# Start of a graph-attention kernel: three more dummy products, two steps of the first unit exchanged, and the tiles that TensorE reads laid at multiples of 512 bytes

## The chip, the cores and the metric

One Trainium2 chip, all 8 cores, each with 16 of the 128 graphs and no traffic between cores. The time is the device time in microseconds of the slowest core.

## The reference

For each graph b, x[b] is 128 nodes by 384 features (float32), adj[b] is 128 by 128 of zeros and ones. Two layers, then a residual and a norm:

```python
for l in range(2):
    m_left, m_right = h @ W_left[l].T, h @ W_right[l].T
    u_left, u_right = h @ m_left^T / sqrt(384), h @ m_right^T / sqrt(384)
    u = u_left * (upper triangle and diagonal of adj) + u_right * (upper triangle, transposed)
    e = exp(u) * adj
    attention = e / (sum(e, axis=2) + 1e-10)
    ctx = attention @ (h @ W_lin[l].T + b_lin[l])
    h = relu(layer_norm(ctx) * ln_a[l] + ln_b[l])
out = layernorm(x + h)
```

## The kernel before

A core takes its 16 graphs as 4 quads of 4. One quad in one layer is a **unit**; there are 8 units in the order (layer, quad) (0,0) (0,1) (0,2) (1,0) (0,3) (1,1) (1,2) (1,3), so that one unit's end runs beside the next one's products. All engines' programs are written out by hand in this order, with semaphores between them.

Every float32 product is made of three fp32r products: each operand is split into a high part (ScalarE copies it to fp32r, `..._hi`) and a low part (VectorE or GpSimd subtracts, `..._lo`), and TensorE adds high x high, high x low and low x high in PSUM (`three_passes`, L442 to L444 in the profile). Before each product the stationary operand is loaded (PEld rows).

Per unit TensorE does, with the features in three chunks of 128 (h is held transposed, `[128, 3, 512]`):

- `sides(u, k)`, k = 0 to 5: W_left and W_right times h. Stationary: 128 columns of `ws`; moving: 512 columns of `h` (256 in the last unit, which is done in 12 half groups). Three chunks by three passes, 9 products a group. Each result is split into `g_hi` and `g_lo`.
- `linear(u, b)`, b = 0 to 3: stationary 128 columns of `h`, moving 384 columns of `wl`. Result plus bias goes to `lin_hi`, `lin_lo`.
- `scores(u, b)`: stationary 128 columns of `h`, moving 256 columns of `g`. VectorE picks left or right and masks, ScalarE takes the exponential, and p is split into `p_hi`, `p_lo`.
- `context(u, b)`: stationary `p`, moving `lin` (384 columns and two more, of which one holds ones and gives the row sum). It is put between the groups of the next unit.

Counted over a core: 378 products of 512 columns and 108 of 256 for sides, 288 of 384 for linear, 288 of 256 for scores, 96 of 384 or 386 for context, and two for a bias.

The start: TensorE first multiplies a zeroed bf16 tile `warm` with itself (`keep_warm(WARM_UP)`, 512 columns each, L458). Meanwhile the SP queue loads chunks 0, 1, 2 of the first quad's h, then weight blocks 2 to 5, and ScalarE's queue loads weight blocks 0 and 1. ScalarE splits weight block 0, h chunk 0, h chunk 1, weight block 1, h chunk 2, then block 2; VectorE follows in the same order with the low parts. TensorE's first two groups of unit 0 are interleaved by chunk, `first_sides(k, c)` for group k and chunk c: (0,0), one dummy product, (0,1), (1,0), (1,1), (0,2), (1,2). Each is three products (L487 to L498). From `sides(0, 2)` on, the ordinary loop runs; its first product is the first one on L442.

The tiles lie in SBUF one after the other in the order in which they are allocated.

Of the kernel before, what the change touches and what calls it, by code (L numbers as in the profile page):

```python
# [25 lines left out]
P = 128  # L26
QB = 4


def gnn_attention_resnorm_kernel(nc, x_nat, x0_t, x_t, adj_pair, w0_blocks, w1_side, w_lin_t, rows, cols, out):  # L30
    fp32, fp32r, bf16, i32 = mybir.dt.float32, mybir.dt.float32r, mybir.dt.bfloat16, mybir.dt.int32
    ALU, ACT = mybir.AluOpType, mybir.ActivationFunctionType

    B, S, H = x_nat.shape
    L = w_lin_t.shape[0]
    NQ = B // QB
    HC = H // P
    QS = QB * S
    NG = 2 * HC
    RING = 4  # L40
    BW = 32
    NB = P // BW
    HX = H + 2
    NM = 3
    WARM_UP, WARM_BETWEEN = 10, 1
    assert S == P and L == 2 and B % QB == 0 and NQ >= 4 and H % P == 0 and QS == 512

    INV_TEMPER = float(1.0 / np.float32(np.sqrt(H)))
# [16 lines left out]
    def quad(u):  # L65
        return UNITS[u][1]

    def is_unit(u, l=None):
        return 0 <= u < NU and (l is None or layer(u) == l)
# [71 lines left out]
    with ctx:  # L141
        def sb(name, shape, dt=fp32):
            return ctx.enter_context(nc.sbuf_tensor(name, shape, dt))
# [2 lines left out]
            return ctx.enter_context(nc.semaphore(name))  # L146


        ws_hi = sb("ws_hi", [P, L, 2, HC, H], fp32r)
        ws_lo = sb("ws_lo", [P, L, 2, HC, H], fp32r)  # L150
        wl_hi = sb("wl_hi", [P, L, HC, H], fp32r)
        wl_lo = sb("wl_lo", [P, L, HC, H], fp32r)


        row_tab = sb("row_tab", [P, 4, H])
        b_lin = [row_tab[:, 0, :], row_tab[:, 1, :]]
        a_row, b_row = row_tab[:, 2, :], row_tab[:, 3, :]
        col_tab = sb("col_tab", [P, 2, HC])
        use_right = sb("use_right", [P, QB, S], i32)
        exponents = sb("exponents", [P, 2, QB])  # L160
        warm = sb("warm", [P, 512], bf16)


        bias_hi, bias_lo = sb("bias_hi", [P, H], fp32r), sb("bias_lo", [P, H], fp32r)
        row_mean = sb("row_mean", [P, S], fp32r)


        def pair(name, shape, dt=fp32):
            return [sb(f"{name}{n}", shape, dt) for n in range(2)]

        h32 = pair("h32_", [P, HC, QS])
        h_hi, h_lo = pair("h_hi", [P, HC, QS], fp32r), pair("h_lo", [P, HC, QS], fp32r)
        lin_hi, lin_lo = pair("lin_hi", [P, QB, HX], fp32r), pair("lin_lo", [P, QB, H], fp32r)
        p_hi, p_lo = pair("p_hi", [P, QB, S], fp32r), pair("p_lo", [P, QB, S], fp32r)
        y = pair("y", [P, QB, HX])
        stat, mv = pair("stat", [P, QB, 6]), pair("mv", [P, QB, 2])
        sd, eps_s, den, k_ln = (pair(n, [P, QB]) for n in ("sd", "eps_s", "den", "k_ln"))
# [1 line left out]
        stat_o, mv_o = pair("stat_o", [P, QB, 9]), pair("mv_o", [P, QB, 2])  # L179
        rstd_o, nb_o = (pair(n, [P, QB]) for n in ("rstd_o", "nb_o"))  # L180
        nb_ln = pair("nb_ln", [P, QB])


        g_hi = sb("g_hi", [P, HC, QB, 2 * S], fp32r)
        g_lo = sb("g_lo", [P, HC, QB, 2 * S], fp32r)
        lin32 = sb("lin32", [P, QB, H])
        masks = [sb(f"masks{n}", [P, 2, QS]) for n in range(NM)]
        adj_nat = sb("adj_nat", [P, QS])
        z_t = sb("z_t", [P, NB, HC, QB, BW])
        x_res = sb("x_res", [P, QB, H])  # L190

        ps_r = ctx.enter_context(nc.psum_tensor("ps_r", [P, RING, QB, S], fp32))
        ps_u = ctx.enter_context(nc.psum_tensor("ps_u", [P, QB, 2 * S], fp32))
# [2 lines left out]
        def group_bank(u, k, bs):  # L196
            return ps_r[:, ring_place(u, "g", k) % RING, bs.start:bs.stop, :]
# [20 lines left out]
        def ctx_bank(b):  # L218
            return ps_c[:, b % 2, :]
# [80 lines left out]
        def soft_count(u, i):  # L300

            return u + i + 1
# [32 lines left out]
        def wait_h_lo(eng, u, c):  # L335

            if u == 0:
                eng.wait_ge(h0_lo_done, c + 1)
            else:
                eng.wait_ge(h_lo_done, HC * (u - 1) + c + 1)  # L340
# [4 lines left out]
        def _(sp):  # L345
# [10 lines left out]
            def load_x(u):  # L356
                if u >= 2:

                    sp.wait_ge(h_hi_done, HC * (u - 1))
                    wait_h_lo(sp, u - 2, HC - 1)  # L360
                sp.dma_start(h32[u % 2][:, :, :].rearrange("p c n -> p (c n)"), x_t[quad(u), :, :]).then_inc(xt_loaded[quad(u)], 16)

            def load_masks(q):
                if q >= 1:
                    sp.wait_ge(mask_done, q)
                if q >= NM:
                    sp.wait_ge(p_full_done, UNIT_OF[1, q - NM] + 1)
                sp.dma_start(masks[q % NM][:, 1, :], adj_pair[q, :, 1, :]).then_inc(adj_loaded, 16)
                sp.dma_start(adj_nat[:, :], adj_pair[q, :, 0, :]).then_inc(adj_loaded, 16)
# [41 lines left out]
            for u in range(NU):  # L411
# [4 lines left out]
                if is_unit(u + 2, 0):  # L416
                    load_x(u + 2)
                if is_unit(u + 2, 0) and quad(u + 2) < NM:
                    load_masks(quad(u + 2))
                if is_unit(u - 1, 0):  # L420
                    move_blocks(u - 1)
                if is_unit(u + 1, 0) and quad(u + 1) >= NM:
                    load_masks(quad(u + 1))
# [16 lines left out]
        def _(pe):  # L440
# [15 lines left out]
            def keep_warm(times):  # L456
                for _ in range(times):
                    pe.matmul(ps_c[:, 0, :], warm[:, 0:P], warm[:, :], start=True, stop=True)  # L458
# [20 lines left out]
            def first_sides(k, c):  # L479

                o, ms = group_bank(0, k, range(QB)), slice(k * P, (k + 1) * P)
                w = ws_hi[:, 0, 0, c, ms], ws_lo[:, 0, 0, c, ms]
                if c == 0:
                    pe.wait_ge(w_hi_done, k + 1)
                if k == 0:
                    pe.wait_ge(h_hi_done, c + 1)
                pe.matmul(o, w[0], h_hi[0][:, c, :], start=c == 0, stop=False)  # L487
                if k == 0:
                    if c == 0:
                        pe.wait_ge(w_lo_done, 1)  # L490
                    pe.matmul(o, w[1], h_hi[0][:, c, :], start=False, stop=False)
                    wait_h_lo(pe, 0, c)
                    last = pe.matmul(o, w[0], h_lo[0][:, c, :], start=False, stop=c == HC - 1)
                else:
                    pe.matmul(o, w[0], h_lo[0][:, c, :], start=False, stop=False)
                    if c == 0:
                        pe.wait_ge(w_lo_done, 2)
                    last = pe.matmul(o, w[1], h_hi[0][:, c, :], start=False, stop=c == HC - 1)  # L498
                if c == HC - 1:
                    last.then_inc(g_done, 1)  # L500
# [31 lines left out]
            def context(u, b):  # L532

                s = u % 2
                if u == 0 and b == 0:
                    pe.wait_ge(pads_done, 1)
                part = soft_count(u, soft_part_of(u, b))
                if u == LAST and b >= 2:
                    pe.wait_ge(act_z_done, path_count(u, b - 2, True))
                elif QB * u + b >= 2:  # L540
                    pe.wait_ge(y_done, QB * u + b - 1)
                o, ps, lins = ctx_bank(b)[:, 0:HX], (p_hi[s][:, b, :], p_lo[s][:, b, :]), (lin_hi[s][:, b, :], lin_lo[s][:, b, :])
                if (u, b) != (LAST - 1, 0) and u < LAST:
                    pe.wait_ge(p_lo_done, part)
                    pe.wait_ge(lin_lo_done, QB * u + b + 1)
                    pe.matmul(o, ps[0], lins[0], start=True, stop=False)  # L546
                    pe.matmul(o[:, 0:H], ps[0], lins[1], start=False, stop=False)  # L547
                    pe.matmul(o, ps[1], lins[0], start=False, stop=True).then_inc(ctx_done, 1)  # L548
                else:

                    pe.wait_ge(p_hi_done, part)
                    pe.wait_ge(lin_hi_done, QB * u + b + 1)
                    pe.matmul(o, ps[0], lins[0], start=True, stop=False)
                    if u == LAST and b >= 2:
                        pe.wait_ge(lin_lo_last_done, b - 1)
                    else:
                        pe.wait_ge(lin_lo_done, QB * u + b + 1)
                    pe.matmul(o[:, 0:H], ps[0], lins[1], start=False, stop=False)
                    pe.wait_ge(p_lo_done, part)
                    pe.matmul(o, ps[1], lins[0], start=False, stop=True).then_inc(ctx_done, 1)  # L560
# [4 lines left out]

            first_sides(0, 0)
            keep_warm(WARM_BETWEEN)
            first_sides(0, 1)
            first_sides(1, 0)
            first_sides(1, 1)  # L570
            first_sides(0, 2)
            first_sides(1, 2)
# [48 lines left out]
        def _(act):  # L621
# [113 lines left out]
            sides0_high(0)  # L735
            for c in range(HC):
                h_high(0, c)
                if c == 1:
                    sides0_high(1)
            for j in range(FIRST, HC):  # L740
                sides0_high(j)
# [76 lines left out]
        def _(dve):  # L818
# [198 lines left out]
            for n in range(2):  # L1017
                nc.vector.memset(lin_hi[n][:, :, H:H + 1].bitcast(fp32), 1.0)
                last = nc.vector.memset(lin_hi[n][:, :, H + 1:HX].bitcast(fp32), 0.0)
            last.then_inc(pads_done, 1)  # L1020

            sides0_low(0)
            for c in range(HC):
                h_low_first(c)
                if c == 1:
                    sides0_low(1)
            for j in range(FIRST, HC):
                sides0_low(j)
# [310 lines left out]
```

## Time and profile before

| | us |
|---|---|
| median of 3 runs | 223.57 |
| the three runs | 223.35, 223.57, 248.23 |
| the profiled execution | 223.7 |
| its span on the slowest core, core 4 | 221.6 |
| spans of the eight cores | 219.8 to 221.6 |
| TensorE busy on core 4 | 208.8 (94%) |
| VectorE / ScalarE / GpSimd busy | 159.6 / 112.1 / 105.8 |

The span runs from a core's first to its last instruction; the profiled execution's time holds 2.1 us more than the longest span. A timeline row is start, duration, engine, line, operation, output <- inputs, stationary and moving sizes; what stands in brackets is the idle time of the engine before it and who ended it. A matmul's duration reaches past the start of the next one, so the cost of a product in a stream is the distance between two starts.

### The profile page before, as it was taken

What the parts mean: (1) busy time and instruction counts of PE and PEld (TensorE: products, weight loads), DVE (VectorE), ACT (ScalarE), POOL (GpSimd) and SP (SyncE); (2) the same over time, 40 slices, a digit from 0 to 9 for tenths busy, and PEclk for the clock granted to TensorE, in tenths of its full rate; (3) what the DMA queues carried; (4) which work ended last, traced back from release to release, by engine and by line L of the source; (5) the groups of instructions that cost most, each with busy time, mean ns of one, the idle gap of its engine ahead of it and who ended that gap; (6) DMA issues with size and microseconds to landing.
All of it is one profiled execution on the core that took longest, in us unless ns stands there. A gap on an engine that the chain in (4) does not pass through costs nothing.

```text
span 221.6 us, 3323 instructions; the slowest of 8 cores (219.8 to 221.6 us)
## 1 busy us (share of the span) xinstructions
PE 208.8 (94%) x1171; PEld 186.3 (84%) x1171; DVE 159.6 (72%) x357; ACT 112.1 (51%) x208; POOL 105.8 (48%) x117
## 2 busy tenths in 40 slices
PE   7899999999999999999999999999999999999920
PEld 2588998899888998899888997899888998999910
DVE  0657765469643886469689974759679986999994
ACT  2557544540548325540578218780468227762761
POOL 2008447253273713263239691264139754397931
PEclk9999999999999999999999999999999999999995
DMA  5996950200134003340223000900130035120033
GB/s 146 280 308 215 282 169 0 95 4 0 49 77 163 1 4 79 71 133 0 53 67 121 1 0 13 271 2 0 47 78 21 0 82 207 57 88 0 0 142 142
DMA packets 11264, 19.22 MB, mean 87 GB/s; under 512 B 1776, under 2 KB 8816, under 8 KB 11248
## 3 DMA queue, kind: packets, MB, share of 16 engines
q1 hardware_dynamic: 10960, 18.62, 27.7%
q10 hardware_dynamic: 288, 0.39, 0.6%
q8 instruction: 9, 0.15, 0.3%
q14 instruction: 7, 0.06, 0.1%
HBM read 12.72 MB, written 3.15 MB: 72 GB/s over the span
## 4 chain that ended last, share of the span: by engine, by line
PE 77%; DVE 13%; issue 3%; ACT 2%; DMA 2%; POOLq 0%; POOL 0%; DVEq 0%; ACTq 0%
PE ps_r L444 18%; PE ps_r L442 18%; PE ps_r L443 18%; PE ps_u L442 4%; PE ps_u L443 4%; PE ps_u L444 4%; PE ps_c L546 2%; DMA z_t<-w_blocks 2%; PE ps_c L548 2%; PE ps_c L547 2%; DVE stat_o L989 2%; DVE y L981 1%; DVE y L967 1%; DVE lin L853 1%; PE ps_r L487 1%
## 5 line engine op out<-in xcount | busy, mean ns | idle before, releaser
L842 DVE TENSOR_TENSOR g_lo<-ps_r,g_hi 128x512 fp32r<-128x512 f32 (+1 forms) x54 | 33.5, 628 | 33.9 <-ACT g_hi L662 33.8
L444 PE MATMUL ps_r<-h_hi,ws_lo 128*128 128x512 f32 (+1 forms) x156 | 57.2, 367 | 0.0
L442 PE MATMUL ps_r<-h_hi,ws_hi 128*128 128x512 f32 (+1 forms) x156 | 57.1, 366 | 0.0
L443 PE MATMUL ps_r<-h_lo,ws_hi 128*128 128x512 f32 (+1 forms) x156 | 56.9, 365 | 0.0
L1189 POOL TENSOR_TENSOR lin_lo<-lin,lin_hi 128x384 fp32r<-128x384 f32 x30 | 29.1, 982 | 51.6 <-ACT lin_hi L672 51.6
L662 ACT ACTIVATE g_hi<-ps_r 128x512 fp32r<-128x512 f32 (+1 forms) x54 | 29.2, 547 | 28.3 <-PE ps_r L444 25.1
L1184 POOL TENSOR_TENSOR h_lo<-h,h_hi 128x512 fp32r<-128x512 f32 x21 | 29.3, 1406 | 21.0 <-ACT h_hi L631 21.0
L444 PEld LDWEIGHTS ps_r<-h_hi,ws_lo 128*128 128x128 f32 x156 | 29.3, 188 | 5.0
L672 ACT ACTIVATE lin_hi<-lin 128x384 fp32r<-128x384 f32 x31 | 15.5, 523 | 35.7 <-DVE lin L853 35.7
L443 PEld LDWEIGHTS ps_r<-h_lo,ws_hi 128*128 128x128 f32 x156 | 29.3, 188 | 4.2
L442 PEld LDWEIGHTS ps_r<-h_hi,ws_hi 128*128 128x128 f32 x156 | 29.3, 188 | 3.9
L442 PE MATMUL ps_r<-wl_hi,h_hi 128*128 128x384 f32 x96 | 32.3, 337 | 0.0
L444 PE MATMUL ps_r<-wl_hi,h_lo 128*128 128x384 f32 x96 | 32.2, 336 | 0.0
L443 PE MATMUL ps_r<-wl_lo,h_hi 128*128 128x384 f32 x96 | 32.2, 336 | 0.0
L442 PE MATMUL ps_u<-g_hi,h_hi 128*128 128x256 f32 x96 | 26.8, 280 | 0.0
L443 PE MATMUL ps_u<-g_lo,h_hi 128*128 128x256 f32 x96 | 26.6, 277 | 0.0
L444 PE MATMUL ps_u<-g_hi,h_lo 128*128 128x256 f32 x96 | 26.5, 276 | 0.0
L442 PEld LDWEIGHTS ps_u<-g_hi,h_hi 128*128 128x128 f32 x96 | 18.0, 188 | 0.4 <-DVE g_lo L842 0.4
L442 PEld LDWEIGHTS ps_r<-wl_hi,h_hi 128*128 128x128 f32 x96 | 18.0, 188 | 0.4 <-DVE wl_lo L834 0.3
L443 PEld LDWEIGHTS ps_r<-wl_lo,h_hi 128*128 128x128 f32 x96 | 18.0, 188 | 0.1
L444 PEld LDWEIGHTS ps_u<-g_hi,h_lo 128*128 128x128 f32 x96 | 18.0, 188 | 0.0
L443 PEld LDWEIGHTS ps_u<-g_lo,h_hi 128*128 128x128 f32 x96 | 18.0, 188 | 0.0
(103 smaller groups left out, 355.8 us busy)
## 6 DMA issues: line engine op xcount, KB each, us to landing
h<-z_t SPq DMA_DIRECT2D x64, 48.0 KB, 1.9
h<-x_t SPq DMA_DIRECT2D x3, 768.0 KB, 8.3
x_res<-x_nat SPq DMA_DIRECT2D x3, 768.0 KB, 6.9
out<-y SPq DMA_DIRECT2D x2, 768.0 KB, 4.2
y<-w_lin_t SPq DMA_DIRECT2D x2, 576.0 KB, 7.4
masks<-adj_pair SPq DMA_DIRECT2D x4, 256.0 KB, 3.7
adj_nat<-adj_pair SPq DMA_DIRECT2D x4, 256.0 KB, 5.3
h<-x_t SPq DMA_DIRECT2D x3, 256.0 KB, 5.6
```

The source lines that it names most:

```text
L442: pe.matmul(out_ap, a_hi, b_hi, start=first, stop=False)
L443: pe.matmul(out_ap, a_hi, b_lo, start=False, stop=False)
L444: return pe.matmul(out_ap, a_lo, b_hi, start=False, stop=last)
L546: pe.matmul(o, ps[0], lins[0], start=True, stop=False)
L547: pe.matmul(o[:, 0:H], ps[0], lins[1], start=False, stop=False)
L548: pe.matmul(o, ps[1], lins[0], start=False, stop=True).then_inc(ctx_done, 1)
L662: nc.scalar.activation(g_hi[:, m, bs.start:bs.stop, side * S:(side + 1) * S], group_bank(u, k, bs), ACT.Copy).then_inc(g_hi_done, 1)
L672: nc.scalar.activation(lin_hi[u % 2][:, b, 0:H], lin_sum(u, b), ACT.Copy).then_inc(lin_hi_done, 1)
L842: nc.vector.tensor_tensor(g_lo[at], group_bank(u, k, bs), g_hi[at].bitcast(fp32), ALU.subtract).then_inc(g_lo_done, 1)
L989: nc.vector.bn_stats(stat_o[u % 2][:, b, 0:6], y[u % 2][:, b, 0:H]).then_inc(stats_o_done, 1)
L1184: nc.gpsimd.tensor_tensor(split_chunk(h_lo, u, c), h32_chunk(u, c), split_chunk(h_hi, u, c).bitcast(fp32), ALU.subtract).then_inc(h_lo_don ...
L1189: nc.gpsimd.tensor_tensor(lin_lo[u % 2][:, b, :], lin32[:, b, :], lin_hi[u % 2][:, b, 0:H].bitcast(fp32), ALU.subtract).then_inc(lin_lo_do ...
```

## The change

1. `WARM_UP` is 13 in place of 10.
2. In unit 0, TensorE does group 1 chunk 0 before group 0 chunk 1, and ScalarE and VectorE split weight block 1 behind h chunk 0 in place of behind h chunk 1.
3. The order of allocation changes, and `spare` puts unused tiles in between, so that `ws`, `wl`, `h`, `p`, `lin_lo` and `lin_hi` begin at multiples of 512 bytes and `g` 192 bytes past one. A row of `lin_hi` has 400 elements (`HS`) in place of 386; the products still read 386 of them. The tiles that TensorE doesn't read are allocated last.

```diff
+    HS = 400
-    WARM_UP, WARM_BETWEEN = 10, 1
+    WARM_UP, WARM_BETWEEN = 13, 1
+    START = dict(ws=0, wl=0, h=0, p=0, g=192, lin_hi=0, lin_lo=0)
...
+        SBUF_BASE = 16512
+        used = [SBUF_BASE]
+
+        def spare(name, start):
+            gap = (start - used[0]) % 512
+            if gap:
+                sb(name, [P, gap // 4])
+            used[0] = start
+
+        spare("spare_ws", START["ws"])
         ws_hi = sb("ws_hi", [P, L, 2, HC, H], fp32r)
         ws_lo = sb("ws_lo", [P, L, 2, HC, H], fp32r)
+        spare("spare_wl", START["wl"])
         wl_hi = sb("wl_hi", [P, L, HC, H], fp32r)
         wl_lo = sb("wl_lo", [P, L, HC, H], fp32r)
+        spare("spare_h", START["h"])
         row_tab = sb("row_tab", [P, 4, H])
-        col_tab = sb("col_tab", [P, 2, HC])
-        use_right = sb("use_right", [P, QB, S], i32)
-        exponents = sb("exponents", [P, 2, QB])
-        warm = sb("warm", [P, 512], bf16)
-        bias_hi, bias_lo = sb("bias_hi", [P, H], fp32r), sb("bias_lo", [P, H], fp32r)
-        row_mean = sb("row_mean", [P, S], fp32r)
         h32 = pair("h32_", [P, HC, QS])
         h_hi, h_lo = pair("h_hi", [P, HC, QS], fp32r), pair("h_lo", [P, HC, QS], fp32r)
-        lin_hi, lin_lo = pair("lin_hi", [P, QB, HX], fp32r), pair("lin_lo", [P, QB, H], fp32r)
+        spare("spare_p", START["p"])
         p_hi, p_lo = pair("p_hi", [P, QB, S], fp32r), pair("p_lo", [P, QB, S], fp32r)
-        y = pair("y", [P, QB, HX])
...
+        spare("spare_g", START["g"])
         g_hi = sb("g_hi", [P, HC, QB, 2 * S], fp32r)
         g_lo = sb("g_lo", [P, HC, QB, 2 * S], fp32r)
+        spare("spare_lin_lo", START["lin_lo"])
+        lin_lo = pair("lin_lo", [P, QB, H], fp32r)
+        spare("spare_lin_hi", START["lin_hi"])
+        lin_hi = pair("lin_hi", [P, QB, HS], fp32r)
...
-lins = (lin_hi[s][:, b, :], lin_lo[s][:, b, :])
+lins = (lin_hi[s][:, b, 0:HX], lin_lo[s][:, b, :])
...
             first_sides(0, 0)
             keep_warm(WARM_BETWEEN)
+            first_sides(1, 0)
             first_sides(0, 1)
-            first_sides(1, 0)
             first_sides(1, 1)
...
             sides0_high(0)
             for c in range(HC):
                 h_high(0, c)
-                if c == 1:
+                if c == 0:
                     sides0_high(1)
...
             sides0_low(0)
             for c in range(HC):
                 h_low_first(c)
-                if c == 1:
+                if c == 0:
                     sides0_low(1)
```

## Rows read from the trace of the kernel before

**Rows 1.** The page: granted clock (tenths, 40 slices) and the chain by engine.

```profile
PEclk9999999999999999999999999999999999999995
...
PE 77%; DVE 13%; issue 3%; ACT 2%; DMA 2%; POOLq 0%; POOL 0%; DVEq 0%; ACTq 0%
```

**Rows 2.** The list of cores: span and mean granted clock.

```profile
core 0: 219.8 us, clock 0.986
...
core 3: 220.5 us, clock 0.986
...
core 4: 221.6 us, clock 0.986
```

**Rows 3.** Timeline of TensorE, core 4: start, us, instruction, idle before.

```profile
1.26 4.45 PE L458 MATMUL ps_c<-warm 128*128 128x512 bf16 x10 [1.26 <-DVE warm L1014]
...
6.74 0.76 PE L487 MATMUL ps_r<-h_hi,ws_hi 128*128 128x512 f32 x1 [1.04 <-ACT h_hi L631]
...
10.62 0.39 PE L498 MATMUL ps_r<-h_hi,ws_lo 128*128 128x512 f32 x1
...
12.91 0.39 PE L442 MATMUL ps_r<-h_hi,ws_hi 128*128 128x512 f32 x1
```

**Rows 4.** Timeline of TensorE, core 0 (first three) and core 3 (last).

```profile
1.25 4.34 PE L458 MATMUL ps_c<-warm 128*128 128x512 bf16 x10 [1.25 <-DVE warm L1014]
...
5.43 0.47 PE L487 MATMUL ps_r<-h_hi,ws_hi 128*128 128x512 f32 x1
...
11.13 0.39 PE L442 MATMUL ps_r<-h_hi,ws_hi 128*128 128x512 f32 x1
...
11.83 0.39 PE L442 MATMUL ps_r<-h_hi,ws_hi 128*128 128x512 f32 x1
```

**Rows 5.** Timelines of ScalarE and VectorE: core 4 (first), core 3 (the others).

```profile
7.41 0.51 ACT L649 ACTIVATE ws_hi<-z_t 128x384 fp32r<-128x384 f32 x1
...
7.33 0.63 ACT L631 ACTIVATE h_hi<-h 128x512 fp32r<-128x512 f32 x1 [1.24 <-DMA h<-x_t]
...
7.97 0.52 ACT L649 ACTIVATE ws_hi<-z_t 128x384 fp32r<-128x384 f32 x1
...
8.60 0.55 DVE L828 TENSOR_TENSOR ws_lo<-z_t,ws_hi 128x384 fp32r<-128x384 f32 x1
```

**Rows 6.** Timeline of TensorE, core 4: ends of four unbroken streams.

```profile
20.92 0.40 PE L444 MATMUL ps_r<-h_hi,ws_lo 128*128 128x512 f32 x1
...
24.41 0.28 PE L442 MATMUL ps_u<-g_hi,h_hi 128*128 128x256 f32 x1
...
28.38 0.28 PE L444 MATMUL ps_u<-g_hi,h_lo 128*128 128x256 f32 x1
...
28.49 0.33 PE L442 MATMUL ps_r<-wl_hi,h_hi 128*128 128x384 f32 x1
...
31.43 0.34 PE L444 MATMUL ps_r<-wl_hi,h_lo 128*128 128x384 f32 x1
...
181.86 0.28 PE L442 MATMUL ps_r<-h_hi,ws_hi 128*128 128x256 f32 x1
...
183.86 0.28 PE L444 MATMUL ps_r<-h_hi,ws_lo 128*128 128x256 f32 x1
```

**Rows 7.** Timeline of TensorE, core 0: first and last product of scores, unit 0.

```profile
22.55 0.28 PE L442 MATMUL ps_u<-g_hi,h_hi 128*128 128x256 f32 x1
...
26.67 0.28 PE L444 MATMUL ps_u<-g_hi,h_lo 128*128 128x256 f32 x1
```

**Rows 8.** Timeline of TensorE, core 4: two products of one context.

```profile
35.91 0.33 PE L547 MATMUL ps_c<-lin_lo,p_hi 128*128 128x384 f32 x1
...
36.08 0.34 PE L548 MATMUL ps_c<-lin_hi,p_lo 128*128 128x386 f32 x1
```

**Rows 9.** Timeline of TensorE, core 4: unit 6, scores, chunk 1 to 2.

```profile
174.94 0.28 PE L444 MATMUL ps_u<-g_hi,h_lo 128*128 128x256 f32 x1
...
175.22 0.39 PE L442 MATMUL ps_u<-g_hi,h_hi 128*128 128x256 f32 x1
```

More of the change, by code:

```diff
@@ L172, in gnn_attention_resnorm_kernel @@
         h_hi, h_lo = pair("h_hi", [P, HC, QS], fp32r), pair("h_lo", [P, HC, QS], fp32r)
-        lin_hi, lin_lo = pair("lin_hi", [P, QB, HX], fp32r), pair("lin_lo", [P, QB, H], fp32r)
+        spare("spare_p", START["p"])
         p_hi, p_lo = pair("p_hi", [P, QB, S], fp32r), pair("p_lo", [P, QB, S], fp32r)
+        spare("spare_g", START["g"])
+        g_hi = sb("g_hi", [P, HC, QB, 2 * S], fp32r)
+        g_lo = sb("g_lo", [P, HC, QB, 2 * S], fp32r)
+        spare("spare_lin_lo", START["lin_lo"])
+        lin_lo = pair("lin_lo", [P, QB, H], fp32r)
+        spare("spare_lin_hi", START["lin_hi"])
+        lin_hi = pair("lin_hi", [P, QB, HS], fp32r)
+        lin32 = sb("lin32", [P, QB, H])
+        masks = [sb(f"masks{n}", [P, 2, QS]) for n in range(NM)]
+        adj_nat = sb("adj_nat", [P, QS])
+        z_t = sb("z_t", [P, NB, HC, QB, BW])
+        x_res = sb("x_res", [P, QB, H])
+        use_right = sb("use_right", [P, QB, S], i32)
+        warm = sb("warm", [P, 512], bf16)
+        bias_hi, bias_lo = sb("bias_hi", [P, H], fp32r), sb("bias_lo", [P, H], fp32r)
+        row_mean = sb("row_mean", [P, S], fp32r)
         y = pair("y", [P, QB, HX])
@@ L181, in gnn_attention_resnorm_kernel @@
         nb_ln = pair("nb_ln", [P, QB])
[L184 to L190, printed above, removed]
+        col_tab = sb("col_tab", [P, 2, HC])
+        exponents = sb("exponents", [P, 2, QB])
         ps_r = ctx.enter_context(nc.psum_tensor("ps_r", [P, RING, QB, S], fp32))
@@ L541, in context @@
                     pe.wait_ge(y_done, QB * u + b - 1)
-                o, ps, lins = ctx_bank(b)[:, 0:HX], (p_hi[s][:, b, :], p_lo[s][:, b, :]), (lin_hi[s][:, b, :], lin_lo[s][:, b, :])
+                o, ps, lins = ctx_bank(b)[:, 0:HX], (p_hi[s][:, b, :], p_lo[s][:, b, :]), (lin_hi[s][:, b, 0:HX], lin_lo[s][:, b, :])
                 if (u, b) != (LAST - 1, 0) and u < LAST:
```

## The prediction

> **What bounds the kernel now.** I read the chain of waits first. TensorE holds 77% of it, VectorE 13% [rows 1]. No other engine has a share of its own that matters before the tail of the last unit. Second, the list of cores beside TensorE's timeline of each. Core 4 is the slowest, cores 0 and 3 end earlier [rows 2]. The first product of `sides(0, 2)` (the first on L442) starts at 12.91 us in core 4 [rows 3], at 11.13 in core 0 and at 11.83 in core 3 [rows 4]. Span less that start is 208.69, 208.67 and 208.67 us. So everything behind this product takes the same 208.7 us in every core, and what a core gains or loses ahead of it arrives at its end unchanged. That splits the change: the first 13 us, and the spacing of the 1,142 products from there on.
>
> **Part one, the start.** In core 4 the ten dummy products are 0.427 us apart ((4.45 - 0.63) / 9 = 0.424), the lower clock, 1.2 GHz. TensorE then idles 1.04 us, begins the first real product at 6.74, and runs on as slowly: nine steps in 3.88 us to 10.62, 0.43 each. The ten steps from there to 12.91 take 0.229 us each, the higher level, 2.4 GHz [rows 3]. The page's line of granted clock shows nine tenths or more from its first slice [rows 1], so here the level is read from the spacing alone. In core 0 the dummy products took 4.34 us and led straight into the first real one at 5.43, which lasts 0.47 us against core 4's 0.76: the clock had risen [rows 4]. What separates the two is that core 4's TensorE had gone idle before it had risen.
>
> Thirteen dummy products at 0.427 us end at 1.26 + 5.55 = 6.81, against the 6.74 at which core 4's data was ready. The gap is filled, the added cost is 0.07 us, and I expect the higher clock from about there on. In a core where the clock rises early the three extra ones are shorter and end before 6.8; they are hidden under the wait described next.
>
> The order: TensorE now does group 1 chunk 0 where it waited for chunk 1 of h. For that ScalarE splits the weights of group 1 ahead of h's chunk 1. In core 3 h's chunk landed first (its split starts at 7.33) and the weights were split at 7.97, their low part at 8.60 [rows 5]. So the new order waits for the later transfer. The SP and ScalarE DMA issues are not moved. In core 3 the low part now starts at 7.97 + 0.56 = 8.53, TensorE's third product of group 1 about 0.60 us later at 9.13, and `sides(0, 2)` 13 steps of 0.229 behind that: 12.11 us, 0.28 later than now. h's chunk 1 is split 0.43 us behind the weights, at 8.40, its low part is usable near 9.8, and the three products put in front cover 0.69 of that; nothing waits longer. In core 4 the weights' split started at 7.41 at the latest [rows 5]; by the same sum `sides(0, 2)` starts at 11.3 to 11.6, 1.3 to 1.6 us earlier. The slowest core is then one like core 3: 12.1 + 208.7 = 220.8 against 221.6. **Start: -0.8 us** on the slowest core; bounds -1.4 (all cores like core 4's new 11.4) and +0.3 (clock gain absent where it isn't needed, late weights everywhere).
>
> **Part two, where the tiles lie.** I worked the addresses out from the order and sizes of the allocations, each start rounded up to 32 bytes. Past a multiple of 512 bytes now: ws and wl 128, h 192, p 256, lin_hi 192 and 224 with rows of 1,544 bytes, lin_lo 256, g 384. After: all 0, g 192, lin_hi's rows 1,600 bytes. Moving operand less stationary operand, now: sides +64, linear -64, scores +192, context 0 for lin_lo and about -64 to 0 for lin_hi. After: 0 for sides, linear and the first row of context, and again +192 for scores. So absolute places move for all, the relative place only for the first three kinds.
>
> What the spacing says [rows 6]: sides of 512 columns (20.92 - 12.91) / 35 = 0.229 us; linear, 384 columns, (31.43 - 28.49) / 17 = 0.173; scores, 256 columns, (28.38 - 24.41) / 35 = 0.1134; sides of 256 columns in the last unit (183.86 - 181.86) / 17 = 0.1176. Half of the low-clock 0.427 is 0.213 for 512 columns, thus 0.160 for 384 and 0.107 for 256. The excess is 16, 13, 7 and 11 ns. The last two have the same shape and differ by 4 ns; they differ in relative place (+192 against +64), which speaks for an effect. Against it: core 0's scores, same addresses, go at (26.67 - 22.55) / 35 = 0.1177 [rows 7], so timing alone can move a stream by as much. For a relative place of 0 the nearest row is lin_lo's product in context, 384 columns: 36.08 - 35.91 = 0.17 [rows 8], no better than linear's 0.173.
>
> Bounds. Gain: all excess gone from the 378 sides of 512, 108 of 256, 288 linear and 96 context products, 6.0 + 1.2 + 3.7 + 1.4 = 12.3 us. Loss: the streams fall into the slower of the spacings seen, 4 ns on 288 scores and as much on each of the 870 others, 4.6 us. I take -2 ns on each of the 870, half of the 4 ns between the two shapes of 256 columns, because that pair is the nearest comparison of places: **-1.7 us**. Scores keep their relative place: nothing. The other engines' reads and writes keep their shapes, and none of them is late for TensorE except as follows.
>
> What is late next: in unit 6 the scores' chunk 2 starts 0.28 us behind the product before, where 0.12 is usual [rows 9], and 0.22 us passes to the next; it waits for VectorE's last g_lo. Unit 4 is alike. If TensorE's products shrink, this wait grows by what the 24 products ahead of it saved, 24 x 2 = 0.05 us a unit for my value: nothing. At the full gain of 12.3 it would be some 0.4 us a unit, 1 to 2 us in all.
>
> The Trainium skill, "TensorE: Matmul & The Clock Gate", Step-by-step, says that the moving operand and the next weights come through two independent SBUF read ports, so that loading weights doesn't take bandwidth from the running product. By it the places can't matter, and part two would be nothing. The rows show 13 to 16 ns that neither clock nor columns explain, but not whose they are, so the rule stands as a rival below.
>
> **Sum.** The profiled run has 223.7 us for a span of 221.6, so 2.1 us lie around it; the median of the runs, 223.57, is 0.1 below. 223.7 - 0.8 - 1.7 = **221.2 us**.
>
> **Rivals.**
> 1. Places do nothing. For: core 0's scores change by 4 ns with no address changed [rows 7]; the 0.17 us at relative 0 [rows 8]. Against: the two kinds of 256 columns. 223.7 - 0.8 = 222.9 us. By the Trainium skill's page named above it would be this one.
> 2. Relative 0 takes away a large part of the excess, say half of 12.3 us, less 0.5 given back to the waits of [rows 9]: 223.7 - 0.8 - 5.7 = 217.2 us. For: the excess is there in every stream and nothing on the other engines goes with it. Against: the one row at relative 0.
> 3. Slower: two operands that start at the same offset meet at the start of every product, and sides, linear and context settle at the slower spacing. At 4 ns on 870 products and 4 on scores it costs 4.6 us: 223.7 - 0.8 + 4.6 = 227.5 us. It decides from the point where it outweighs the start, 1 ns a product. For: linear at -64 and sides at +64 both lie near each other and have the larger excess, scores at +192 the smallest. Against: lin_lo at 0 isn't slower.
> 4. The dummies don't raise core 4's clock: it stays low until about 10, three dummy products more, `sides(0, 2)` at about 12.8, start gain 0.1: with my value for the places 221.9 us.
>
> **How the numbers follow.** Forecast 0.46, rival 1 0.22, rival 2 0.20, rival 3 0.07, rival 4 0.05. The measurement tells about 2% from no change, 4.5 us, so faster means below 219.1. That is most of rival 2 and the forecast's own lower edge: 0.20. Slower, above 228.0, is the far end of rival 3: 0.03. The rest is 0.77. The range reaches from 217.0, which takes in rival 2's middle, to 223.9, which takes in rival 1 with a late weight transfer; beyond lie 0.1 on the low side and 0.07 on the high.
>
> **What would show it.** In every core the dummy products end at 0.22 us spacing or lead without idle time into the first real one, and no real product is 0.43 us apart. ScalarE's second weights' split comes ahead of h's chunk 1, and `sides(0, 2)` starts between 11.2 and 12.2 in all cores. Span less that start is the second part by itself: 207.0 for my value, 208.7 for rival 1, under 204 for rival 2, over 210 for rival 3. Spacing: sides 0.227, linear 0.171, scores unchanged at 0.113. The prediction is wrong if the spacing of any kind moves by over 5 ns, or if cores still differ by over 1.5 us.

## The result, and the profile after

The changed kernel takes **222.72 us** (median of 22 runs, 222.22 to 223.89) against 223.62 for the kernel before in the same rounds. The ratio is 0.9969, 95% interval 0.9956 to 0.9981: 0.7 us (0.4 to 1.0) faster. That is a real gain, but a small one. I had forecast 221.2, which is 2.4 us of gain. The time lies in the range given; the gain is about a third of the forecast. A few executions of any of these kernels take about 248 us, at a lower granted clock (0.81) in some cores; ratios and means here leave them out.

The page of the changed kernel, granted clock and the chain by engine (they answer to [rows 1]):

```profile
PEclk9999999999999999999999999999999999999995
...
PE 76%; DVE 14%; issue 4%; DMA 3%; ACT 2%; POOLq 0%; POOL 0%; ACTq 0%; DVEq 0%
```

The list of cores ([rows 2]):

```profile
core 0: 220.8 us, clock 0.987
core 1: 219.9 us, clock 0.984
core 2: 219.0 us, clock 0.981
core 3: 219.9 us, clock 0.981
core 4: 220.3 us, clock 0.983
core 5: 220.5 us, clock 0.986
core 6: 220.2 us, clock 0.981
core 7: 220.1 us, clock 0.988
```

TensorE still holds three quarters of the chain, and core 0 is now the slowest, where core 4 was. Core 4's start on TensorE (it answers to [rows 3]; L472 is the dummy product, L501 to L512 are the first groups, L456 begins `sides(0, 2)`):

```profile
1.26 4.70 PE L472 MATMUL ps_c<-warm 128*128 128x512 bf16 x13 [1.26 <-DVE warm L1028]
5.61 0.58 PE L501 MATMUL ps_r<-h_hi,ws_hi 128*128 128x512 f32 x1
...
7.55 0.50 PE L501 MATMUL ps_r<-h_hi,ws_hi 128*128 128x512 f32 x1 [0.65 <-ACT ws_hi L663]
...
11.22 0.39 PE L456 MATMUL ps_r<-h_hi,ws_hi 128*128 128x512 f32 x1
```

Here the data came earlier and the dummies were at the higher level sooner: thirteen took 4.70 us. Core 0 is the case to look at, first TensorE, then ScalarE:

```profile
1.26 5.72 PE L472 MATMUL ps_c<-warm 128*128 128x512 bf16 x13 [1.26 <-DVE warm L1028]
6.42 0.80 PE L501 MATMUL ps_r<-h_hi,ws_hi 128*128 128x512 f32 x1
7.06 0.40 PE L505 MATMUL ps_r<-h_hi,ws_lo 128*128 128x512 f32 x1
7.29 0.40 PE L507 MATMUL ps_r<-h_lo,ws_hi 128*128 128x512 f32 x1
7.53 0.39 PE L472 MATMUL ps_c<-warm 128*128 128x512 bf16 x1
8.97 0.50 PE L501 MATMUL ps_r<-h_hi,ws_hi 128*128 128x512 f32 x1 [1.04 <-ACT ws_hi L663]
...
12.66 0.39 PE L456 MATMUL ps_r<-h_hi,ws_hi 128*128 128x512 f32 x1
```

```profile
4.59 0.61 ACT L645 ACTIVATE h_hi<-h 128x512 fp32r<-128x512 f32 x1
8.39 0.52 ACT L663 ACTIVATE ws_hi<-z_t 128x384 fp32r<-128x384 f32 x1 [3.19 <-DMA z_t<-w_blocks]
8.82 1.14 ACT L645 ACTIVATE h_hi<-h 128x512 fp32r<-128x512 f32 x2
```

The thirteen dummies are 0.424 us apart here and lead into the first real product; the products from 7.06 on are 0.23 apart, the higher level. So the dummies did their part. Then TensorE idles 1.04 us for the split of weight block 1: its transfer landed at 8.37 us in the raw records, chunk 1 of h at 6.99. The old order could have worked on that chunk. `sides(0, 2)` starts at 12.66.

Span less that start is 220.8 - 12.66 = 208.14 us against 208.67 in the same core before: half a microsecond less behind this product. The streams of core 0 (they answer to [rows 6]): first and last product of sides, linear and scores in unit 0, and of sides with 256 columns in the last unit.

```profile
12.66 0.39 PE L456 MATMUL ps_r<-h_hi,ws_hi 128*128 128x512 f32 x1
...
20.59 0.39 PE L458 MATMUL ps_r<-h_hi,ws_lo 128*128 128x512 f32 x1
...
23.96 0.28 PE L456 MATMUL ps_u<-g_hi,h_hi 128*128 128x256 f32 x1
...
27.93 0.28 PE L458 MATMUL ps_u<-g_hi,h_lo 128*128 128x256 f32 x1
28.04 0.34 PE L456 MATMUL ps_r<-wl_hi,h_hi 128*128 128x384 f32 x1
...
31.00 0.33 PE L458 MATMUL ps_r<-wl_hi,h_lo 128*128 128x384 f32 x1
...
181.08 0.28 PE L456 MATMUL ps_r<-h_hi,ws_hi 128*128 128x256 f32 x1
...
183.10 0.28 PE L458 MATMUL ps_r<-h_hi,ws_lo 128*128 128x256 f32 x1
```

Against core 4 before [rows 6]: sides (20.59 - 12.66) / 35 = 0.2266 us, was 0.229; scores (27.93 - 23.96) / 35 = 0.1134, unchanged, though 0.0043 less than in core 0 before [rows 7]; linear (31.00 - 28.04) / 17 = 0.174, was 0.173; sides of 256 columns (183.10 - 181.08) / 17 = 0.119, was 0.118. One stream is faster, one equal, two are slower.

Cores 4 and 5 don't follow. Core 4 ends at 220.3 though it began `sides(0, 2)` at 11.22: 209.1 us behind it, 0.9 us more than core 0; core 5 has 208.9. The last products of `sides(3, 1)` and the context behind them in core 4:

```profile
83.13 0.39 PE L458 MATMUL ps_r<-h_hi,ws_lo 128*128 128x512 f32 x1
84.13 0.41 PE L560 MATMUL ps_c<-lin_hi,p_hi 128*128 128x386 f32 x1 [0.61 <-issue]
```

"Issue" means that the profile shows nothing that was waited for; one step earlier it does. ScalarE of core 4, and then of core 1, at `relu_affine`:

```profile
67.87 0.82 ACT L652 ACTIVATE h<-h,col_tab 128x512 f32<-128x512 f32 x1 [2.88 <-DMA h<-z_t]
```

```profile
66.21 0.81 ACT L652 ACTIVATE h<-h,col_tab 128x512 f32<-128x512 f32 x1 [0.76 <-DMA h<-z_t]
```

ScalarE waits 2.88 us in place of 0.76 for the block move, and carries the lateness along its queue to the high part of p, for which VectorE waits before it makes the low part. VectorE of core 4 and of core 1, 1.66 us apart as the two starts of ScalarE are:

```profile
83.34 0.69 DVE L905 TENSOR_TENSOR p_lo<-ps_u,p_hi 128x512 fp32r<-128x512 f32 x1 [0.79 <-ACT p_hi L704]
```

```profile
81.68 0.69 DVE L905 TENSOR_TENSOR p_lo<-ps_u,p_hi 128x512 fp32r<-128x512 f32 x1 [0.79 <-ACT p_hi L704]
```

The context needs this low part, which ends at 84.03, and starts at 84.13.

### The profile page after: what moved, and what is told of

The parts are those of the page before. It is cut to its first block, busy times and chain, and to the rows that moved or that the text cites. A ratio compares the mean times of both kernels' runs of the same rounds, so it can differ in the third digit from the quotient of the medians.

```text
span 220.8 us, 3329 instructions; the slowest of 8 cores (219.0 to 220.8 us)
## 1 busy us (share of the span) xinstructions
PE 207.9 (94%) x1174; PEld 185.7 (84%) x1174; DVE 161.0 (73%) x357; ACT 111.5 (50%) x208; POOL 110.2 (50%) x117
## 4 chain that ended last, share of the span: by engine, by line
PE 76%; DVE 14%; issue 4%; DMA 3%; ACT 2%; POOLq 0%; POOL 0%; ACTq 0%; DVEq 0%
PE ps_r L457 18%; PE ps_r L458 18%; PE ps_r L456 18%; PE ps_u L456 4%; PE ps_u L457 4%; PE ps_u L458 4%; DMA z_t<-w_blocks 3%; PE ps_c L560 2%; PE ps_c L562 2%; PE ps_c L561 2%; DVE stat_o L1003 2%; DVE y L995 2%; DVE y L981 1%; DVE lin L867 1%; DVE y L973 1%
## 5 line engine op out<-in xcount | busy, mean ns | idle before, releaser
L456 PE MATMUL ps_r<-h_hi,ws_hi 128*128 128x512 f32 (+1 forms) x156 | 56.9, 365 | 0.0
L1203 POOL TENSOR_TENSOR lin_lo<-lin,lin_hi 128x384 fp32r<-128x384 f32 x30 | 32.5, 1097 | 48.4 <-ACT lin_hi L686 48.4
L456 PEld LDWEIGHTS ps_r<-h_hi,ws_hi 128*128 128x128 f32 x156 | 29.4, 188 | 4.0
L456 PE MATMUL ps_r<-wl_hi,h_hi 128*128 128x384 f32 x96 | 32.1, 335 | 0.0
L456 PE MATMUL ps_u<-g_hi,h_hi 128*128 128x256 f32 x96 | 26.8, 279 | 0.1
L456 PEld LDWEIGHTS ps_u<-g_hi,h_hi 128*128 128x128 f32 x96 | 18.0, 188 | 0.6 <-DVE g_lo L856 0.5
L456 PEld LDWEIGHTS ps_r<-wl_hi,h_hi 128*128 128x128 f32 x96 | 18.0, 188 | 0.1
```

Of the source, the lines that this page charges most:

```text
L456: pe.matmul(out_ap, a_hi, b_hi, start=first, stop=False)
L1203: nc.gpsimd.tensor_tensor(lin_lo[u % 2][:, b, :], lin32[:, b, :], lin_hi[u % 2][:, b, 0:H].bitcast(fp32), ALU.subtract).then_inc(lin_lo_do ...
```

## The experiments

All four stand against the kernel before, in five rounds of the same session on one chip, 12 runs each. They separate the three parts of the change: each alone, and the exchange once more by leaving it out.

**Dummies alone.**

```diff
-    WARM_UP, WARM_BETWEEN = 10, 1
+    WARM_UP, WARM_BETWEEN = 13, 1
```

> The kernel before with 13 dummy products in place of 10, nothing else. Theory A (dummies and places each give something, the exchange costs in cores where weight block 1 lands late): no core shows products of 0.43 us after the dummies, sides(0, 2) starts by 11.9 us in every core where the kernel before has 12.91 in core 4, the median is 0.5 to 0.9 us under the kernel before, and span less that start stays at 208.7. Rival B (the whole gain of the change, 0.7 us, is the placement's): median within 0.2 us of the kernel before. Rival C (three dummies more delay the first real product where the data was ready early): 0.1 to 0.6 us slower.

Measured: 222.74 us against 223.63, ratio 0.9965 (0.9942 to 0.9988): 0.8 us faster, 0.3 to 1.3. `sides(0, 2)` starts between 11.14 and 12.02 us in the eight cores. The latest is core 5:

```profile
1.26 4.45 PE L458 MATMUL ps_c<-warm 128*128 128x512 bf16 x13 [1.26 <-DVE warm L1014]
6.65 0.47 PE L487 MATMUL ps_r<-h_hi,ws_hi 128*128 128x512 f32 x1 [0.94 <-ACT h_hi L631]
...
12.02 0.39 PE L442 MATMUL ps_r<-h_hi,ws_hi 128*128 128x512 f32 x1
```

TensorE idles 0.94 us, nearly as long as core 4 before [rows 3], and yet the first real product lasts 0.47 and not 0.76: thirteen products in 4.45 us, so the clock was up before the idle time. It rose behind the eighth dummy, which ten would have reached too. Core 1 shows what the three more do:

```profile
1.26 5.34 PE L458 MATMUL ps_c<-warm 128*128 128x512 bf16 x13 [1.26 <-DVE warm L1014]
6.37 0.47 PE L487 MATMUL ps_r<-h_hi,ws_hi 128*128 128x512 f32 x1
```

Its first twelve dummies start 0.40 to 0.43 us apart, the thirteenth 0.30 behind, and no idle time follows. Of the 24 core traces with thirteen dummies (this run, the changed kernel and the change without the exchange), 14 have the first ten all at the lower clock; none has a real product at the lower clock behind the first. Of the 24 with ten dummies (the kernel before, the exchange alone and the placement alone), 19 have all ten at the lower clock, and seven have such products; in five of these `sides(0, 2)` starts only at 12.6 to 12.9. Theory A holds in the main, B and C fall. Two of A's signs were a little off: the latest start is 12.02, not 11.9, and span less that start is 208.4 to 208.7 in six cores, 209.1 and 209.5 in two. This one line gives as much as the whole change.

**The exchange alone.**

```diff
             first_sides(0, 0)
             keep_warm(WARM_BETWEEN)
+            first_sides(1, 0)
             first_sides(0, 1)
-            first_sides(1, 0)
...
-                if c == 1:
+                if c == 0:
                     sides0_high(1)
```

(and the same for `sides0_low(1)`)

> The kernel before with group 1 chunk 0 of unit 0 ahead of group 0 chunk 1, ten dummy products. Theory A: sides(0, 2) starts later than with the old order wherever weight block 1 lands after chunk 1 of h (0.3 us, up to 1 us where it lands 1 us or more later), and a core with the low clock after ten dummies keeps it; median 0 to 0.5 us above the kernel before. Rival B (the exchange fills the wait for chunk 1 of h and is itself the gain of the start): 0.4 to 0.8 us under the kernel before.

Measured: 224.03 us, ratio 1.0022 (1.0001 to 1.0043): 0.5 us slower, barely beyond the uncertainty. Rival B, that the exchange is the gain, falls. Core 4:

```profile
1.26 4.45 PE L458 MATMUL ps_c<-warm 128*128 128x512 bf16 x10 [1.26 <-DVE warm L1014]
6.46 0.77 PE L487 MATMUL ps_r<-h_hi,ws_hi 128*128 128x512 f32 x1 [0.76 <-ACT h_hi L631]
7.03 0.63 PE L491 MATMUL ps_r<-h_hi,ws_lo 128*128 128x512 f32 x1
...
12.82 0.39 PE L442 MATMUL ps_r<-h_hi,ws_hi 128*128 128x512 f32 x1
```

The start at the lower clock is back, as in core 4 before, and so is the late `sides(0, 2)`: with ten dummies the order doesn't touch what makes the slowest core. Theory A's median fits, its sign doesn't: in the profiled execution `sides(0, 2)` starts on average at 11.81 us in the eight cores, at 11.83 in the kernel before. So why it is slower this execution doesn't show.

**The placement alone.**

```diff
+    HS = 400
+    START = dict(ws=0, wl=0, h=0, p=0, g=192, lin_hi=0, lin_lo=0)
...
+        spare("spare_ws", START["ws"])
```

(and the rest of the allocation as in the change; ten dummies, the old order)

> The kernel before with the placement alone: tiles at multiples of 512 bytes, g 192 past, ten dummy products, the old order. Theory A, from the trace of the changed kernel: span less the start of sides(0, 2) is 208.2 to 208.3 us in most cores in place of 208.7, median 0.3 to 0.5 us under the kernel before. Rival B (the places do nothing, the 0.45 us come from the start's other timing): span less that start 208.7, median within 0.15 us. Rival C (the placement also delays a block move, as in cores 4 and 5 of the changed kernel): over 209 in one or two cores, median 0.2 us above to 0.3 under.

Measured: 223.87 us, ratio 1.0012 (0.9991 to 1.0032): no change. Yet TensorE's streams are those of the changed kernel, 226.7 ns for sides in unit 0, and span less the start of `sides(0, 2)` is 208.16 to 208.26 us in five of the cores. The kernel before has 208.4 to 208.7. So the cores that no late transfer touches (undisturbed cores from here on) have their 0.2 to 0.5 us, and the slowest core doesn't. The slowest is core 5 with 221.5 us, this time the one with the lower clock:

```profile
1.26 4.45 PE L472 MATMUL ps_c<-warm 128*128 128x512 bf16 x10 [1.26 <-DVE warm L1028]
7.07 0.77 PE L501 MATMUL ps_r<-h_hi,ws_hi 128*128 128x512 f32 x1 [1.37 <-ACT h_hi L645]
...
12.85 0.39 PE L456 MATMUL ps_r<-h_hi,ws_hi 128*128 128x512 f32 x1
...
20.78 0.39 PE L458 MATMUL ps_r<-h_hi,ws_lo 128*128 128x512 f32 x1
21.33 0.44 PE L456 MATMUL ps_r<-wl_hi,h_hi 128*128 128x384 f32 x1 [0.16 <-DVE wl_lo L848]
```

Sides end at 20.78, and the first linear product comes 0.55 us later where 0.23 is usual: `wl_lo` isn't split yet. This wait takes 0.3 us. It isn't the placement's own: in core 4 before the same step is 21.18 - 20.92 = 0.26, but with the exchange alone, at the old places, it is 0.49 in core 4 and 0.47 in core 6. What the placement gained before that point in this core (35 steps of 2.3 ns) only makes the wait longer. Theory A's spacing is right, its time is wrong. Rival C's late block move is there, in core 2, with 208.7 behind `sides(0, 2)` and not over 209.

**The change without the exchange.**

```diff
# against the changed kernel
-            first_sides(1, 0)
             first_sides(0, 1)
+            first_sides(1, 0)
...
-                if c == 0:
+                if c == 1:
                     sides0_high(1)
```

> The changed kernel without the exchange: 13 dummy products, the placement, the old order of groups. Theory A (the exchange costs): median 1.0 to 1.3 us under the kernel before, so 0.3 to 0.6 under the changed kernel; sides(0, 2) starts by 11.9 in all cores. Rival B (the exchange is neutral): 0.7 us under the kernel before, as the changed kernel. Rival C (the exchange pays): 0.2 to 0.5 us under the kernel before.

Measured: 222.84 us, ratio 0.9969 (0.9947 to 0.9992), the same as the changed kernel. `sides(0, 2)` starts at 11.96 us at the latest, near theory A's 11.9, but the median isn't 0.3 us below the changed kernel; rival B, that the exchange is neutral beside thirteen dummies, fits. The intervals are about 0.5 us wide on each side, so neither a cost of 0.3 nor rival C's small gain is excluded.

**All runs together.** The slowest core is the largest of eight numbers; their mean shows small effects better. Mean span of a core over the runs, the mean over the runs of the slowest core's span, and from the profiled execution the latest start of `sides(0, 2)`. The means in the third column are uncertain by some 0.05 us, those in the fourth by 0.1 to 0.2:

```
kernel                    runs   mean core   slowest   latest start
before                      34      220.30    221.53          12.91
dummies                     12      220.02    220.68          12.02
exchange                    12      220.62    221.96          12.82
placement                   12      220.14    221.75          12.85
dummies + placement         10      219.84    220.67          11.96
all three (the change)      22      219.97    220.67          12.66
```

Three more dummies take 0.85 us off the slowest core by themselves (221.53 to 220.68), 1.1 beside the placement (221.75 to 220.67), and 0.3 off the mean core both times. The placement takes 0.16 off the mean core by itself and 0.18 beside the dummies (220.02 to 219.84), and nothing off the slowest. The exchange adds 0.32 to the mean core by itself (220.30 to 220.62), and 0.13 beside the other two (219.84 to 219.97), which is little more than the uncertainty. So beside the dummies the placement and the exchange about cancel.

**The late block move.** It isn't the change's: the dummies alone and the exchange alone, with the old places, have it too. Of the first move's 256 completions (16 DMAs with 16 each) in the raw records, the last comes 0.00 to 0.14 us behind the 255th in 39 of the 48 core traces, and 1.4 to 2.05 us behind it in nine:

```
kernel                 cores with a late last completion, first move
before                 none
dummies                6 (1.71 us), 7 (1.54)
exchange               0 (1.40), 1 (2.05)
placement              2 (1.58)
dummies + placement    4 (1.51), 6 (1.65)
all three              4 (1.40), 5 (1.67)
```

Span less the start of `sides(0, 2)` is 0.3 to 1.1 us more in these nine than in the median of the other cores of the same kernel. With dummies alone such a core is the slowest, core 6 with 221.0 us. ScalarE and TensorE of it:

```profile
68.72 0.82 ACT L638 ACTIVATE h<-h,col_tab 128x512 f32<-128x512 f32 x1 [2.91 <-DMA h<-z_t]
```

```profile
83.98 0.40 PE L444 MATMUL ps_r<-h_hi,ws_lo 128*128 128x512 f32 x1
84.98 0.41 PE L546 MATMUL ps_c<-lin_hi,p_hi 128*128 128x386 f32 x1 [0.61 <-issue]
```

A move in fewer DMAs wasn't tried, and what makes the one completion late stays open. Nor was a version with only the relative or only the absolute places moved.

## Why the prediction was wrong

**The start, dummies: right in direction, in part in its reason.** My -0.8 us for the start held about -1.1 for the dummies (12.91 to core 3's 11.83) and +0.28 for the exchange. Thirteen dummies alone measured -0.8 in the median and -0.85 on the mean of the slowest core, so that the same figure comes out is in part luck. That the late starts at the lower clock go is shown: with thirteen dummies none of 24 core traces has real products at the lower clock behind the first, with ten seven of 24 have. My reason was that the gap ahead of the first real product would be filled. In core 0 of the changed kernel it was. In core 5 of the dummies' run it wasn't, and the clock had risen all the same. And idle time ahead of the rise isn't by itself what separates a slow start from a fast one, as I had read from cores 4 and 0: core 3 before did its ten dummies as slowly as core 4, idled 0.54 us, and its first real product lasts 0.47.

**The start, exchange: its bound failed.** I worked the cost out from core 3, whose weight block was split 0.64 us behind h's chunk 1: `sides(0, 2)` at 12.1 at the latest. The landing varies from core to core and execution to execution. In core 0 after, block 1 landed 1.38 us behind h's chunk 1, TensorE idled 1.04 us, and the start was 12.66. My "between 11.2 and 12.2 in all cores" was wrong on both sides: 10.81 to 12.66. The direction was right: the new order waits for the later of two transfers, 0.16 to 1.38 us later in all eight cores. In size my 0.28 us is near what the exchange alone adds to the mean core, 0.32; beside thirteen dummies it adds 0.13 there and nothing that shows in the median.

**The places: the failed term.** I took -2 ns on each of 870 products, 1.7 us. Measured, the first product of `sides(0, 2)` to the last of all went from 198.46 to 198.75 us down to 198.23 to 198.26 in the undisturbed cores: 0.2 to 0.5 us. My sign for this part was span less the start of `sides(0, 2)`, 207.0 us; it came to 208.2 to 208.35 in these cores. The reason for the size was a comparison of sides with 256 columns (0.1176) with scores (0.1134), put down to their relative places. But with relative place 0 these very sides became slower, 119.2 ns in most streams. Core 0's mean steps, in ns, in the kernel before and in the changed kernel:

```
stream                     before   after
sides(0, 2 to 5), 512       229.0   226.7
scores, unit 0              117.8   113.3
linear(0, 2 and 3)          176.8   173.8
sides(5, 0 and 1), 512      228.9   229.1
sides(5, 4 and 5), 512      229.8   226.6
linear(5, 0 and 1)          174.5   173.6
linear(5, 2 and 3)          173.2   173.8
scores, unit 5              113.8   113.3
sides(7, 0 and 1), 256      117.8   119.2
scores, unit 6              122.0   122.7
```

Only some sides streams gain over 2 ns, linear moves both ways, and the last unit's sides lose. All 1,141 steps of core 0 from the first product of `sides(0, 2)` on, added up:

```
steps                              count   mean before   mean after  change, us
sides, 512 columns                   337      229.3 ns     228.2 ns       -0.37
sides, 256 columns                   100      117.8        119.2          +0.14
linear                               270      174.4        174.0          -0.10
scores                               277      115.5        115.0          -0.13
one kind to another, and context     145      180.1        178.5          -0.23
longer than 260 ns (waits)            12      373          393            +0.24
```

So where I took -2 ns on each product, sides of 512 gave -1.1, linear -0.4, sides of 256 +1.4, and 0.24 us of what was gained went into longer waits. In unit 6 the wait of [rows 9] is back and larger, 174.43 - 174.11 = 0.32 us in core 0 after (scores, chunk 1 to 2), was 0.28:

```profile
174.11 0.28 PE L458 MATMUL ps_u<-g_hi,h_lo 128*128 128x256 f32 x1
174.43 0.38 PE L456 MATMUL ps_u<-g_hi,h_hi 128*128 128x256 f32 x1
```

That is the "given back" that I had priced at 0.05 a unit, and there it came to about 0.04; over all twelve waits it is 0.24 us, which I had put at nothing. The scores, for which I had forecast nothing, gave as much as any: unit 0's in five cores were at 117.8 before and none is now, 35 x 4.5 ns = 0.16 us. But this isn't the addresses' work alone. At the old places nine of 24 core traces have unit 0's scores at 117.8 and the others at 113.4 to 113.9, with the same addresses; at the new places all 24 have 113.3. What chooses between the two at the old places, the start's timing being all that I know to differ, wasn't isolated.

The Trainium skill, "TensorE: Matmul & The Clock Gate", Step-by-step, describes two independent read ports for the moving operand and the next weights; I took from it rival 1, that places do nothing. The placement alone, with the same start, changed sides from 229.0 to 226.7 ns in every core, so this inference was too strong. Its time, 222.9 us, was nevertheless the nearest of all, partly by luck: the places do something, but an effect of 1 to 3 ns that isn't one-signed showed nothing on the slowest core.

**That every core takes the same time behind `sides(0, 2)`: wrong, in the execution it was read from as well.** I read 208.7 us in three cores and concluded that a gain arrives at the end unchanged. Cores 5 and 6 of the same execution take 208.4: there unit 0's scores go at 113.4 ns, in five of the others at 117.8. Two waits break it further: the block move's late completion in nine of 48 core traces, and `wl_lo` where a core begins late. By my own sign the prediction was wrong here as well: cores still differ by 220.8 - 219.0 = 1.8 us, where I had named 1.5.

**The sum.** In the profiled execution the slowest core went from 221.6 to 220.8: 0.25 us of it at the start (12.91 to 12.66, another core), 0.55 behind it. The runs with the dummies alone have the whole gain of the medians; placement and exchange together add nothing to it.

Three things stay open. The exchange costs 0.5 us with ten dummies and nothing that shows in the median with thirteen; why, the profiled executions don't say. Whether absolute or relative places move the spacing wasn't tried. And what decides, in a given core, when the clock rises isn't shown.

## What to carry to other kernels

With the slowest of eight cores as the metric, ask of each gain whether it reaches the core that is slowest in that execution: the dummies did, because the late start at the lower clock made the maximum; the placement, 0.2 to 0.5 us in every undisturbed core, didn't. Don't price a change by a few ns of difference between two kinds of products; move one tile and read the same stream. When the order of first work is exchanged, take the landing times of both transfers in all cores, not in one.

## What was not expected of the hardware

- One completion of 256 comes 1.4 to 2.05 us behind the others, in nine of 48 core traces, always in the first of the four block moves, and up to 1.1 us of it reaches the end.
- Steps of a stream repeat to 0.1 ns across cores and units (226.6, 229.1, 113.3) and change in jumps, by 0.5 to 5 ns, with the places; at the old places the same stream of the same kernel also differs from core to core (113.4, 113.9 and 117.8).
- Idle time behind the dummies doesn't decide the clock by itself. With ten dummies in 4.45 us and 0.83 us idle, core 6 before begins at the lower clock and core 0 of the exchange alone at the higher (TensorE, in this order; the second number is the first product's duration):

```profile
6.53 0.77 PE L487 MATMUL ps_r<-h_hi,ws_hi 128*128 128x512 f32 x1 [0.83 <-ACT h_hi L631]
```

```profile
6.54 0.47 PE L487 MATMUL ps_r<-h_hi,ws_hi 128*128 128x512 f32 x1 [0.83 <-ACT h_hi L631]
```
